# Order of TensorE's work in two cross attentions, and of ScalarE's exponentials in the first

**Trace summary.** The page is one execution under the profiler, slowest core; times in us unless marked ns, Lnnn a source line. Parts: engine busy times, 40 slices in busy tenths (PEclk is TensorE's granted clock), DMA queues, the critical chain, the costliest instruction groups (busy, mean ns, idle before and its releaser), DMA issues.

```text
span 170.4 us, 3339 instructions; the slowest of 8 cores (168.5 to 170.4 us)
## 1 busy us (share of the span) xinstructions
PE 157.6 (92%) x1179; PEld 111.2 (65%) x1179; DVE 108.2 (63%) x297; ACT 100.0 (59%) x244; POOL 80.6 (47%) x158
## 2 busy tenths in 40 slices
PE   6999999998998999999999989999987899999991
PEld 2485676876764646669999456454443455799991
DVE  1656677767415687669857644799876323676674
ACT  3367787666732457478975453977765743554430
POOL 2406648896995539519800303378673401053240
PEclk9999999999999999999999999999999699999999
DMA  5478999559100000000000340000000000000001
GB/s 114 102 176 260 337 327 263 203 177 336 64 4 0 0 0 0 4 0 0 0 6 2 92 170 0 0 4 0 0 4 0 0 4 0 0 0 6 0 0 31
DMA packets 3427, 11.44 MB, mean 67 GB/s; under 512 B 370, under 2 KB 1651, under 8 KB 2644
## 3 DMA queue, kind: packets, MB, share of 16 engines
q1 hardware_dynamic: 3412, 11.24, 21.6%
HBM read 11.11 MB, written 0.13 MB: 66 GB/s over the span
## 4 chain that ended last, share of the span: by engine, by line
PE 64%; ACT 14%; DVE 12%; issue 4%; DMA 3%; POOL 1%; SPq 0%; DVEq 0%; ACTq 0%
PE PS L250 60%; ACT a_probs L1139 6%; DMA a_wqk<-in_wqk 3%; DVE a_negmax L1464 3%; DVE a_qk_low L1432 2%; ACT b_probs L1223 2%; ACT a_qk_high L1132 1%; DVE e_max L1828 1%; ACT a_probsT L1147 1%; DVE pack_start L1647 1%; PE PS L564 1%; PE PS L624 1%; ACT e_probsT L1360 1%; PE PS L772 1%; POOL b_inv_norms L423 1%
## 5 line engine op out<-in xcount | busy, mean ns | idle before, releaser
L250 PE MATMUL PS<-ones_for_clock 128*128 128x512 bf16 x76 | 22.0, 420 | 1.3 <-POOL ones_for_clock L446 1.3
L423 POOL TENSOR_TENSOR rstd<-bn_mean_var,minus_half 128x1 f32<-128x1 f32 (+2 forms) x8 | 5.3, 672 | 33.2 <-DVE bn_mean_var L1395 19.9
L1828 DVE TENSOR_REDUCE e_max<-PS 128x2 f32<-128x1024 f32 x16 | 18.8, 1220 | 1.8 <-PE PS L250 1.8
L1139 ACT ACTIVATE a_probs<-PS,a_negmax 128x256 f32<-128x256 f32 x32 | 14.8, 472 | 8.2 <-DVE a_negmax L1464 8.2
L1360 ACT ACTIVATE e_probsT<-PS 128x512 f32<-128x512 f32 x28 | 15.0, 599 | 5.2 <-PE PS L250 5.2
L1647 DVE SCALAR_TENSOR_TENSOR pack_start<-PS,router,pack_start 128x128 f32<-128x128 f32 x50 | 14.3, 344 | 4.9 <-PE PS L250 4.7
L462 POOL TENSOR_SCALAR a_probs<-a_probs,a_recip 128x256 f32<-128x256 f32 x32 | 14.9, 480 | 4.6 <-DVE a_recip L1476 4.6
L250 PEld LDWEIGHTS PS<-ones_for_clock 128*128 128x128 bf16 x76 | 7.5, 105 | 10.9 <-issue 4.5
L548 POOL TENSOR_TENSOR hidden<-silu,up 128x256 f32<-128x256 f32 x9 | 6.6, 735 | 14.2 <-ACT silu L1277 14.2
L441 POOL TENSOR_TENSOR c_w_low<-c_w,c_w_high 128x256 fp32r<-128x256 f32 x16 | 11.6, 727 | 1.3
L1277 ACT ACTIVATE silu<-PS 128x512 f32<-128x512 f32 (+1 forms) x17 | 9.9, 581 | 3.9 <-PE PS L250 3.9
(11 more groups left out here) (258 smaller groups left out, 422.6 us busy)
## 6 DMA issues: line engine op xcount, KB each, us to landing
c_w<-in_w SPq DMA_DIRECT2D x2, 1024.0 KB, 12.5
pack_fw<-in_fw SPq DMA_DIRECT2D x1, 1104.0 KB, 12.0
f_gate<-in_fg SPq DMA_DIRECT2D x1, 1088.0 KB, 13.4
f_up<-in_fu SPq DMA_DIRECT2D x1, 1088.0 KB, 6.2
pack_cw<-in_cw SPq DMA_DIRECT2D x1, 1028.0 KB, 17.2
pack_ew<-in_ew SPq DMA_DIRECT2D x1, 838.0 KB
pack_aw<-in_aw SPq DMA_DIRECT2D x1, 768.0 KB, 9.2
a_wv<-in_wv SPq DMA_DIRECT2D x2, 256.0 KB, 3.7
```

The lines of the kernel that those rows point to most:

```text
L250: return mm_(o, l, r, start=first, stop=last)
L1139: last = A(PA[h % 4][:, i * N:(i + 1) * N], pb(h % 3, i * N, (i + 1) * N), ACT.Exp, bias=NMXA[:, 2 * h + i:2 * h + i + 1], accum_out=SUMA[ ...
L1828: V.tensor_reduce(ME[g % 2][:, i * JY:(i + 1) * JY].rearrange("p (h a) -> p h a", a=2)[:, :, a:a + 1], PS[:, w % 2 * 1024:(w % 2 + 1) * 10 ...
```

**Timings so far.**

| what | before |
|---|---|
| device time, median of 3 runs | 172.09 us (171.74 to 172.29) |
| device time of the profiled execution | 172.19 us |
| span of its slowest core (core 3) | 170.4 us |
| spans of the 8 cores | 168.5 to 170.4 us |
| PE busy (matmuls) | 157.6 us, 92% of the span |
| DVE (VectorE) busy | 108.2 us, 63% |
| ACT (ScalarE) busy | 100.0 us, 59% |
| POOL (GpSimd) busy | 80.6 us, 47% |
| chain of waits, share of the span | PE 64%, ACT 14%, DVE 12% |

**Reference program.**

```python
x = x + _L0_attn_ref(_layernorm(x), ...)                   # "a"
x = x + _L0_xattn_ref(ctx_768, _layernorm(x), mask, ...)   # "b", first cross attention
x = x + _L0_ffn_ref(_layernorm(x), ...)                    # "c", 8 experts
x = x + _L1_attn_ref(_layernorm(x), ...)                   # "d"
x = x + _L1_xattn_ref(_layernorm(x), ctx_768, ...)         # "e", second cross attention
x = x + _L1_ffn_ref(_layernorm(x), ...)                    # "f", 16 experts and a shared one
```

```python
kv = jnp.concatenate([xn @ Wkv.T, ln @ Wlkv.T], axis=1)
qn, kn = rmsnorm(q, qn_g) * SCALE, rmsnorm(k, kn_g)
attn = jnp.einsum('bhid,bhjd->bhij', qn, kn)
attn = jnp.where(full_mask[:, None, None, :], attn, -jnp.finfo(attn.dtype).max)
attn = jax.nn.softmax(attn, axis=-1)
out = jnp.einsum('bhij,bhjd->bhid', attn, v)
return out.transpose(0, 2, 1, 3).reshape(b, m, INNER) @ Wo.T + bo
```

```python
scores = jnp.einsum('bnhd,bmhd->bhnm', q, k) * scale
attn = jax.nn.softmax(scores, axis=-1)
out = jnp.einsum('bhnm,bmhd->bnhd', attn, v).reshape(B, N, IMAGE_DIM)
h = jax.nn.relu(out @ W1 + b1)
return h @ W2 + b2
```

**Patch.** In the first cross attention ScalarE does the four units' exponentials in a row and the four copies behind them. The latents' part of unit 1 goes to the other half of its bank (`LATENTS_AT`), so that turning unit 1 no longer waits for the copy of unit 0. The sums of a query tile are cut 4 + 2 steps instead of 3 + 3, all turns stand ahead of them, and only the last two steps wait for ScalarE's copies. In the second cross attention scores 14 and 15 each stand further ahead in TensorE's order, the last turned pair of the third group (`e_turned(2, 3)`) stands in front of `e_maxima(4)`, and VectorE moves the second group's sums out (`e_blocks(1)`) behind maximum 15 instead of 14. No operation is added or left out.

```diff
--- before.py
+++ after.py
@@ -366,6 +366,7 @@
             return slice(c0, c0 + 512)
 
         TURNED_BANKS = ((6, 7), (0, 7), (3, 1), (2, 4))
+        LATENTS_AT = (0, N, 0, 0)
         OUT_BANKS = (6, 0)
         SUM_BANKS = (7, 6, 3, 2)
         KEY_BANKS = (5, 4, 6, 6)
@@ -766,9 +767,7 @@
                 for mt in range(6):
                     if u == 0 and mt == MT:
                         pe.wait_ge(S["b_exp"], 2)
-                    if u == 1 and mt == MT:
-                        pe.wait_ge(S["b_ptc_act"], 1)
-                    bank, c0 = (context, mt * P) if mt < MT else (latents, (mt - MT) * P)
+                    bank, c0 = (context, mt * P) if mt < MT else (latents, LATENTS_AT[u] + (mt - MT) * P)
                     last = turn(pb(bank, c0, c0 + P), probs_block(u, mt), ident)
                 last.then_inc(S["b_pt"], 1)
 
@@ -776,6 +775,7 @@
 
                 if a == 0:
                     pe.wait_ge(S["b_ptc_dve"], HX * (i + 1))
+                if b == 6:
                     pe.wait_ge(S["b_ptc_act"], HX * (i + 1))
                 for mt in range(a, b):
                     for hd in range(HX):
@@ -814,12 +814,12 @@
             b_turn(1)
             keep_clock(3, 1)
             b_turn(2)
-            b_weigh(0, 0, 3)
             b_turn(3)
-            b_weigh(0, 3, 6)
-            b_weigh(1, 0, 3)
+            b_weigh(0, 0, 4)
+            b_weigh(0, 4, 6)
+            b_weigh(1, 0, 4)
             b_project(0)
-            b_weigh(1, 3, 6)
+            b_weigh(1, 4, 6)
             b_project(1)
             pe.wait_ge(loaded["ew"], 16 * (2 + JY))
 
@@ -1063,18 +1063,18 @@
             e_scores(13)
             e_maxima(3)
             e_turned(1, 3)
+            e_scores(14)
             e_weigh(1, 1)
             e_turned(2, 0)
-            e_scores(14)
+            e_scores(15)
             e_weigh(1, 2)
             e_turned(2, 1)
             e_weigh(1, 3)
-            e_scores(15)
             e_turned(2, 2)
             e_weigh(2, 0)
+            e_turned(2, 3)
             e_maxima(4)
             e_weigh(2, 1)
-            e_turned(2, 3)
             e_turned(3, 0)
             e_turned(3, 1)
             e_weigh(2, 2)
@@ -1225,7 +1225,8 @@
 
             def b_copy(u):
                 act.wait_ge(S["b_pt"], u + 1)
-                A(PTX[u][:, M:TK], pb(TURNED_BANKS[u][1], 0, N), ACT.Copy).then_inc(S["b_ptc_act"], 1)
+                latents = pb(TURNED_BANKS[u][1], LATENTS_AT[u], LATENTS_AT[u] + N)
+                A(PTX[u][:, M:TK], latents, ACT.Copy).then_inc(S["b_ptc_act"], 1)
 
             def b_copy_out(i):
                 act.wait_ge(S["b_u"], i + 1)
@@ -1233,10 +1234,10 @@
 
             b_exps(0)
             b_exps(1)
+            b_exps(2)
+            b_exps(3)
             b_copy(0)
-            b_exps(2)
             b_copy(1)
-            b_exps(3)
             b_copy(2)
             b_copy(3)
             b_copy_out(0)
@@ -1849,7 +1850,7 @@
             dve.wait_ge(S["e_constants"], 2)
             for w in range(NT * HY // 2):
                 e_maximum(w)
-                if w in (10, 14):
+                if w in (10, 15):
                     e_blocks((w - 10) // 4)
 
             dve.wait_ge(S["e_t"], copied(GY - 1))
```

**Outcome.** Run time went down by 1.4%.

The kernel after takes 170.08 us (median of 4 runs, 169.41 to 170.64), against 172.14 us (4 runs, 171.74 to 172.29) for the kernel before: a ratio of 0.9856, with a 95% interval of 0.9812 to 0.9901. The ratios here are given with their intervals and are not the quotients of the medians (0.988 for these two), which lie inside the intervals.

What follows compares the result with a forecast made beforehand. The end of the second cross attention was taken as bound by a chain of VectorE's last maxima, GpSimd's negatives, TensorE's last maxima and the fourth group's exponentials. 172.1 - 1.8 - 0.8 + 0.4 = 169.9 us, range 168.5 to 171.4.

Steps and rivals of the forecast that it cites:

- The first term: End of second cross attention: earlier last maxima and a shorter ScalarE gap bring the fourth group's exponentials 1.8 us earlier.
- 0.4 us of the gap of 2.13: Second cross attention: of ScalarE's 2.13 us gap, some 0.4 us stays, as two exponentials of 0.51 us each fill it.
- 0.2 us of delay from the scores put before the turned pairs: Second cross attention: scores 14 and 15, put ahead of the turned pairs, delay the exponentials by 0.2 us more.
- the last maxima would come 1.7 us sooner: Second cross attention: without the 0.90 us wait and the copy between maxima, the last maxima come about 1.7 us earlier.
- The second term: TensorE's clock no longer falls behind the shortened gaps: another 1.5 us or so, even chance, counted as 0.8 us.
- The third term: First cross attention: VectorE's later first addition delays its work leading to the next layer's norm; 0.4 us counted lost.
- TensorE works without a break, and the change only reorders it: First cross attention: TensorE has no stops there, so the change was taken to bring no gain.
- The path: First cross attention: first projection 0.3 us later behind four steps of sums; VectorE's first addition from 70.05 to about 70.5.
- the way to the other side: Early scores delay exponentials by what maxima win, 0.4 us loss stays, lowered clock stays or comes earlier: 172.8 us; slower 0.07.

**Why the prediction was right, and where it was not.**

The forecast was 169.9 us, in a range of 168.5 to 171.4, and 170.08 us was measured. Of its three terms one has the wrong sign, and the other two were mis-sized, so that the nearness is in part luck.

**The main cause.** At full clock the second cross attention became 1.42 us shorter, from 17.17 to 15.75 us between its first move of sums and its last transpose, on every core of three kernels that have the whole edit (the kernel after, one with this edit alone, and one with another edit to the first cross attention). In the kernel before, ScalarE stood 2.13 us before the last pair of the third group's exponentials, and the fourth group's came behind that pair. A string of others ended the gap: VectorE's maximum 15 at 129.31 us, GpSimd's negatives, TensorE's last maxima at 131.14. The fourth group needs that string and VectorE's copy behind it; the third group's last pair does not, and stood behind it only by TensorE's order, in one row with the first pair of the fourth group:

```profile
131.63 0.64 PE L250 MATMUL PS<-e_probsT,e_values 128*32 128x256 f32 x8
131.73 0.42 DVE L1857 CAST e_q_with_max<-PS 128x256 fp32r<-128x256 f32 x1 [1.20 <-PE PS L250]
...
132.19 0.72 PE L250 MATMUL PS<-e_q_with_max,e_k_stacked 64*128 64x256 f32 x8
```

Two edits attack that gap, and each alone does most of the work: scores 14 and 15 further ahead in TensorE's order, and the third group's last pair in front of the last maxima. With the early scores alone the stretch took 16.07 us (1.10 us won): the string starts sooner. With the early pair alone it took 16.21 us (0.96 us won): the string is as late as before, and ScalarE has two exponentials to do meanwhile. Together they win 1.42 us and not 2.06, since they fill the same gap, and what is left of it is 0.16 and 0.45 us. The start of the fourth group's exponentials shows the same amounts: 11.29 us into the stretch before (two of six exponentials behind 132.72, so about 133.74 - 122.45), 10.30 with the early pair alone, 10.18 with the early scores alone, 9.85 with both.

**The first term, 1.8 us from that gap, was mis-sized.** The forecast left 0.4 us of the gap of 2.13 and allowed 0.2 us of delay from the scores put before the turned pairs. These figures give 1.5 us; the 1.8 us written behind them did not follow from them. In the runs the scores put in front delayed ScalarE by nothing: the pair of exponentials before the gap began 7.05 us into the stretch before (129.50 - 122.45) and 7.06 us after (130.07 - 123.01). The first two pairs of the fourth group's exponentials then ended 13.32 us into the stretch before (135.77 - 122.45) and 11.91 us after (134.92 - 123.01), 1.41 us sooner. The forecast that the last maxima would come 1.7 us sooner fell too. The negatives came 1.91 us sooner (8.15 us into the stretch, then 6.24), the maxima only 0.46 us (8.69, then 8.23): the pair in front of them waits for exponentials itself. With that pair put back behind them, they came 7.58 us into the stretch (130.41 - 122.83).

**The second term, the clock, had the right mechanism and was counted too high.** On three of the eight profiled cores of before the granted clock fell to 0.50 some 2.4 us after the end of TensorE's gap in front of the last maxima, and the stretch took 18.31 us there instead of 17.17: 1.14 us, not 1.5. Half the clock is the lower of TensorE's two levels, 1.2 GHz. The windows of core 3 before show it (the columns are the window, busy us with instruction counts of the engines, then the granted clock):

```profile
core 3: us, PE busy (x) PEld busy (x) DVE busy (x) ACT busy (x) POOL busy (x), PEclk, DMA share, GB/s
...
130.00:131.00 1.00, 0.11 (x4) 0.00 (x0) 0.53 (x1) 0.59 (x2) 0.32 (x2) 1.00 0.00 0
...
133.00:134.00 1.00, 0.62 (x5) 0.40 (x6) 0.46 (x1) 1.00 (x3) 0.92 (x3) 0.76 0.00 0
134.00:135.00 1.00, 1.00 (x14) 0.54 (x16) 0.00 (x0) 1.00 (x3) 0.15 (x1) 0.50 0.00 0
135.00:136.00 1.00, 1.00 (x14) 0.19 (x6) 0.00 (x1) 0.77 (x2) 0.00 (x0) 0.50 0.00 0
```

TensorE was busy for 0.11 of the microsecond from 130 to 131 us. In the kernel after no microsecond from 126 to 138 us holds less than 0.80, and no core record of that kernel or of any other with an edit to the second cross attention, 248 in all, shows the fall; the kernel before showed it in 20 of 152 core records of one set of runs and in 14 of 96 of another. Four matmuls on ones in the gap of before, with no other change, cut it to 3 of 80, and the total stayed at a ratio of 0.9993 (0.9953 to 1.0033). So the fall belongs to the gap for the most part, and removing it is worth less in the total than the three profiled cores suggested, since the total follows the slowest of eight cores. In 31 runs of before (these two sets) the slowest core was one with the fall in 16. With 1.14 us taken from every core that has the fall, the slowest core comes 0.4 us earlier on average: an estimate from the recorded spans, in place of the 0.8 us that were counted. 1.42, 0.34 and 0.4 us make 2.16, and the medians differ by 2.06 us. That the clock is the rest is an estimate and not shown by the total, since the interval of the ratio runs from 1.7 to 3.2 us.

The Trainium skill, in "TensorE: Matmul & The Clock Gate", section "What's actually happening", states that a gate lets half or all of the clock pulses through by how busy TensorE has lately been, and that the watch on this runs freely, so that the moment of a change depends on where the work falls in it. The trace agrees on the level (0.50 granted). It is in keeping with the second, too, without showing it: cores 3 and 7 of before start the same instructions within 0.04 us of each other from 117 to 133 us, and only core 3's clock fell.

**The third term, 0.4 us lost in the first cross attention, has the wrong sign: 0.34 us were won.** The step that failed is "TensorE works without a break, and the change only reorders it". A merged row of 24 matmuls, 1.73 us long, hides a stop. The row of the weight loads beside it shows the stop, 0.22 us, in the kernel before:

```profile
67.87 1.73 PE L250 MATMUL PS<-b_probsT,b_values 128*64 128x128 f32 x24
...
67.97 0.69 DVE L1579 COPY b_probsT<-PS 128x512 f32<-128x512 f32 x1 [0.99 <-PE PS L772]
...
68.72 0.64 PEld L250 LDWEIGHTS PS<-b_probsT,b_values 128*64 128x64 f32 x12 [0.22 <-DVE b_probsT L1579]
```

The second half of these 24 needs the copy of unit 3, which ends at 67.97 + 0.69 = 68.66 us. The change turns unit 3 ahead of all sums; the copy runs beneath the sums of the other tile, and 40 matmuls go through in 2.40 us without a stop. That outweighs the 4 matmuls more in front of the first projection: measured from VectorE's normalised latent keys (57.74 us before, 58.65 after), VectorE's first addition comes at 12.16 us (70.81) instead of 12.31 (70.05), 0.15 us sooner and not 0.4 later.

The path was wrong as well. What ends this cross attention is the second projection, and the 4 matmuls moved ahead of the first one are 4 less in front of the second. Before:

```profile
69.95 0.88 PE L250 MATMUL PS<-b_probsT,b_values 128*64 128x128 f32 x12
...
71.20 0.49 PE L250 MATMUL PS<-pack_xw,b_outT 64*128 64x128 f32 x4 [0.38 <-ACT b_outT L1232]
...
71.72 0.35 DVE L1586 SCALAR_TENSOR_TENSOR pack_start<-PS,b_recip,x_plus_bias 128x128 f32<-128x128 f32 x1
```

And after:

```profile
70.71 0.66 PE L250 MATMUL PS<-b_probsT,b_values 128*64 128x128 f32 x8
...
71.75 0.49 PE L250 MATMUL PS<-pack_xw,b_outT 64*128 64x128 f32 x4 [0.38 <-ACT b_outT L1233]
...
72.29 0.35 DVE L1587 SCALAR_TENSOR_TENSOR pack_start<-PS,b_recip,x_plus_bias 128x128 f32<-128x128 f32 x1
```

VectorE's addition for the second tile so comes at 13.64 us (72.29 - 58.65) instead of 13.98 (71.72 - 57.74), and that is the 0.34 us. In both kernels it starts 0.52 to 0.54 us behind the start of the second projection. The whole stretch, from those keys to ScalarE's high part of the next layer's input, took 16.45 us against 16.79, with the edit to the first cross attention alone as with the whole change. With the turn of unit 3 put back behind the first four steps it took 17.03 us.

So the total came out within 0.2 us of the forecast by errors that cancel: 1.8 + 0.8 - 0.4 was forecast; 1.42 and 0.34 us were measured in the two stretches, and a remainder of 0.3 us. The time given for the way to the other side, 172.8 us, has 0.3 us in it that no term names: 172.1 and the 0.4 us of the first cross attention make 172.5.

**What to carry to other kernels.**

When a consumer stands in a gap that a long string of other engines ends, there are two ways to shorten it: start the string sooner, or put ready work into the gap. Try each alone; here they brought 1.10 and 0.96 us, and 1.42 us together, so the second one was worth less than a half of what it brought by itself. Before calling an engine full, look inside a merged row of matmuls by the weight loads' waits beside it. The length divided by the count does not show a stop: the 24 matmuls with the stop take 0.072 us each, and 12 without one, in 0.88 us, 0.073. Ask also which of several like steps ends the layer: here the second projection and not the first. And judge a reordering of half a microsecond by the difference of two start times within one layer, read on all cores, not by the total.

**What the runs showed of the hardware.**

- The order of instructions fixes the time of a stretch very closely: over eight cores and several kernels it repeats within 0.05 us as long as the clock is up. What differs between cores and runs comes from elsewhere: the start of the first stretch, behind layer "a" and its loads, lies anywhere from 56.6 to 58.9 us in the profiled executions, and the metric is the slowest of eight such cores.
- A stop of TensorE of one microsecond can be followed, some 2.4 us later, by a fall of its clock to 0.50 that costs another 1.14 us, on some cores only: 34 of 248 core records of the kernel before. With the stop filled it was 3 of 80, and with the stop shortened to 0.40 us by other work 0 of 80. What else decides it was not found.
